# Gated cross-attention and experts: values without padding, merged copies, and small work placed anew

## The chip, the core and the metric

One NeuronCore of a Trainium2 chip runs the whole kernel. Five engines work in parallel, each in the order of its own queue: TensorE (PE, with its weight loads as PEld), VectorE (DVE), ScalarE (ACT), GpSimd (POOL) and SyncE (SP), which here issues most DMAs. They meet through semaphores. The metric is the device time of one launch in microseconds.

## The reference

The input is x, 64 batches of 128 tokens of width 128, and a context of 77 keys per batch. All of it is in float32.

```
x = x + tanh(g_xattn) * attention(layernorm(x), ctx, group_prob = fside, mask)
    # 16 heads of width 8: softmax(q k / sqrt(8) + mask) * group_prob, times v, times wo
x = x + tanh(g_ffn) * experts(layernorm(x))
    # 32 experts of 64 hidden units: sigmoid gates, the 4 largest kept,
    # relu(x keys) * gate, times values, summed
```

## The kernel before

The kernel has an attention part of 64 steps t, one for each batch, and then an expert part of 16 groups of 4 batches. All orders are written out by hand. In an attention step five batches are in work at once: `step(t, ...)` of each engine makes the logits and exponentials of batch t, the sums, the value projection and the weights' transposes of t-1, the products of weights and values of t-2, the addition to x of t-3, and the normalised input of t+3. Steps -3 to 11 and 28 to 31 and 40 on are written out singly (`peeled`), with extra work at their end (`extra(t)`); steps 12 to 27 and 32 to 39 are loops over four steps.

The 77 keys are split into 64 main keys (`KMAIN`) and 13 remaining ones (`KREM`). Two heads, an even and an odd one, share the 128 partitions of a transposed weight matrix. What each engine does in a step, by line:

- TensorE: projection of q and k (L399, L400), logits (L379, L386, L391), output projection of t-3 (L474), transposes of heads 8 to 15 (L425), values (L408 for the remaining keys, L412 for the main ones), products of weights and values (L456, in three rounds over four strips of 32 columns), transposes of `wmain` (L435), then `xn`, `wrem` and `rexp` (L489, L492, L494).
- ScalarE: copy of four transposed weight blocks (L680), the normalised input (L686), k and q (L691, L694), two copies of 256 columns out of bank 6 (L700 for `wrem`'s transposes, L704 for those of `xn` and `rexp`), eight heads' exponentials one by one with their sums (L673), in their middle the widening of the 16 reciprocals to 128 columns (`rexp`, L712), and the exponential of the other eight heads in one (L718).
- VectorE: sums of eight heads (L951), negated maxima (L959, L976), reciprocals (L966), addition to x (L971), weights times group_prob (L983), subtraction of the maxima for heads 8 to 15 (L995), values plus bias (`vmain` L1002, `vrem_m` L1004), and the division (`oT`, L1010); L718 waits for L995.
- GpSimd: `wmain` (L1273), `wrem` in two operations (L1280), `vrem` (L1289), `kblk`, the keys laid out by heads (L1294), the mask (L1298), `xb` (L1302), then in most steps one or two operations that split the experts' weights into two float16 parts (L1312 to L1316).

For L412 the weights of v are laid out with zeros: a strip of 32 columns for each pair of heads has 8 columns filled for each half of the partitions, 256 columns in all (`wv_st`, `bv_st`), so that L1002 writes a complete `vmain` with its zeros.

Beside these run the layer norms' statistics. The fifth slice of them, 44 columns, is turned into means and reciprocal roots by GpSimd in `normal_part(4, k)`, k = 0 to 3, at the end of steps 28 to 31: 9, 5, 4 and 5 operations of 44 elements, most of which wait for the one before. ScalarE waits for the result at the end of step 31. VectorE computes scale factors for the float16 weights at the end of step 6 (`scales`, L1028 to L1045, nine operations), and the gates of the first expert group at the end of steps 47 to 52 (`gates` to `gates_kept`).

SyncE issues the loads of a step in one order: the mask once the mask two batches before is used, group_prob, the context, and group_prob transposed once L983 is done.

Of the kernel before, what the change touches and what calls it, by code (L numbers as in the profile page):

```python
# [31 lines left out]
P = 128  # L32
# [38 lines left out]
W1_COLS = 4 * HALF * STRIP // 2 + HALF * STRIP + 5 * P  # L71
# [4 lines left out]
def build(nc, x, ctx_in, fside, mask, w0_in, w1_in, eyes_in, late_w, keys, values, fsideT, out, gates_dram):  # L76
    with ExitStack() as stack:
# [19 lines left out]
        wv_st = w1[:, 0:2 * HALF * STRIP].rearrange("p (e c) -> p e c", e=2)  # L97
        bv_st = w1[:, 2 * HALF * STRIP:3 * HALF * STRIP]
        wv_sb, wo_sb, remmask, bv_rows, bo_rows = (w1[:, 3 * HALF * STRIP + k * P:3 * HALF * STRIP + (k + 1) * P] for k in range(5))
# [39 lines left out]
        ct = sb("ct", [P, 2, 2 * P])  # L139
# [10 lines left out]
        wmain, wrem = sb("wmain", [P, HALF // 2, P]), sb("wrem", [P, 2, P])  # L150
        wT = sb("wT", [P, 2, 10, P])
# [73 lines left out]
        def steps(eng, step, extra, early=lambda i, j: None, late=lambda i, j: None):  # L225
# [15 lines left out]
            peeled(MID * UNROLL, (MID + 1) * UNROLL)  # L241
            looped(MID + 1, LAST // UNROLL, late)
            peeled(LAST, B)
# [113 lines left out]
        def _(pe):  # L357
# [10 lines left out]
            def step(t, p, used, slot, used4):  # L368
# [25 lines left out]
                def project_qk(u, up, slot, loads):  # L394
# [4 lines left out]
                    pe.matmul(o[:, 0:P], wq_sb[:], ct[:, up, 0:P], start=True, stop=True)  # L399
# [243 lines left out]
        def _(act):  # L643
# [22 lines left out]
            def step(t, p, used, slot, used4):  # L666
# [42 lines left out]
                if batch(t - 1):  # L709
# [117 lines left out]
        def _(dve):  # L827
# [365 lines left out]
            def extra(t):  # L1193
# [28 lines left out]
                if t == GATED:  # L1222
                    gates(0)
# [266 lines left out]
```

## Time and profile before

| | |
|---|---|
| median of 3 runs | 725.35 us (725.23 to 725.37) |
| profiled execution | 726.28 us |
| its span, first to last instruction | 724.50 us |
| granted clock of TensorE, mean | 0.995 |
| busy: PE / DVE / ACT / POOL | 695.5 / 601.3 / 537.7 / 589.5 us |

In the profile's slices ScalarE falls from nine tenths to about half at some 370 us; there the attention part ends. TensorE is at nine tenths or more nearly throughout. Start times are read from the timeline as the start of an instruction; its busy time includes its latency, so two neighbours on one engine may overlap, and the cost of one in its engine's queue is better read from start to start.

### The profile page before, as it was taken

What the parts mean: (1) busy time and instruction counts of PE and PEld (TensorE: products, weight loads), DVE (VectorE), ACT (ScalarE), POOL (GpSimd) and SP (SyncE); (2) the same over time, 40 slices, a digit from 0 to 9 for tenths busy, and PEclk for the clock granted to TensorE, in tenths of its full rate; (3) what the DMA queues carried; (4) which work ended last, traced back from release to release, by engine and by line L of the source; (5) the groups of instructions that cost most, each with busy time, mean ns of one, the idle gap of its engine ahead of it and who ended that gap; (6) DMA issues with size and microseconds to landing.
All of it is one profiled execution on the core that took longest, in us unless ns stands there. A gap on an engine that the chain in (4) does not pass through costs nothing.

```text
span 724.5 us, 21832 instructions
## 1 busy us (share of the span) xinstructions
PE 695.5 (96%) x5988; PEld 427.4 (59%) x5988; DVE 601.3 (83%) x1547; ACT 537.7 (74%) x1923; POOL 589.5 (81%) x881
## 2 busy tenths in 40 slices
PE   5898999999899999999999999999999999999997
PEld 4666777777677776677654444444444444444443
DVE  7899999998899999999978989776667776677753
ACT  5698999999899998999946555555555555655543
POOL 2668988889988989978868887887887887888885
PEclk9899999999999999999999999999999999999999
DMA  9422222222222222236408887998888988888983
GB/s 348 158 61 56 68 68 71 61 73 58 59 69 66 66 69 59 61 101 180 131 1 185 189 201 196 224 225 198 196 194 205 228 212 191 201 199 201 235 201 91
DMA packets 69703, 102.44 MB, mean 141 GB/s; under 512 B 16896, under 2 KB 52096, under 8 KB 69120
## 3 DMA queue, kind: packets, MB, share of 16 engines
q1 hardware_dynamic: 68624, 96.99, 54.3%
q10 hardware_dynamic: 1008, 4.59, 1.6%
q8 instruction: 34, 0.56, 0.3%
q14 instruction: 37, 0.30, 0.1%
HBM read 96.31 MB, written 5.24 MB: 140 GB/s over the span
## 4 chain that ended last, share of the span: by engine, by line
PE 57%; ACT 20%; DVE 10%; issue 6%; POOL 3%; DMA 2%; ACTq 1%; POOLq 0%; DVEq 0%; SPq 0%
ACT soft L673 12%; PE ps L572 8%; PE ps L573 7%; PE ps L574 7%; PE ps L588 7%; PE ps L590 7%; PE ps L589 7%; ACT xn L686 2%; PE ps L456 2%; DMA mask_in<-in_mask 2%; PE ps L379 2%; PE ps L435 1%; DVE negmax L976 1%; ACT qT L694 1%; ACT wT L680 1%
## 5 line engine op out<-in xcount | busy, mean ns | idle before, releaser
L1324 POOL TENSOR_TENSOR hid_lo<-hid,hid_hi 128x512 f16<-128x512 f32 x256 | 292.8, 1159 | 59.8 <-ACT hid_hi L772 48.1
L772 ACT CAST hid_hi<-hid 128x512 f16<-128x512 f32 x256 | 156.6, 617 | 152.2 <-DVE hid L1117 152.0
L1117 DVE SCALAR_TENSOR_TENSOR hid<-ps,gates_wide 128x512 f32<-128x512 f32 x256 | 176.1, 689 | 90.3 <-PE ps L574 65.6
L673 ACT ACTIVATE soft<-ps,negmax 128x77 f32<-128x77 f32 x512 | 169.4, 406 | 14.3 <-DVE negmax L959 13.8
L673 ACT ACTIVATION_READ_ACCUMULATOR soft<-ps,negmax 128x1 f32 x512 | 140.3, 286 | 0.0
L1273 POOL TENSOR_TENSOR wmain<-soft,prob_g 128x512 f32<-128x512 f32 x64 | 75.9, 1187 | 41.5 <-ACT soft L673 41.2
L572 PE MATMUL ps<-x_hi,keys_hi 128*128 128x512 f16 x256 | 97.2, 380 | 0.9 <-DVE x_all L971 0.9
L588 PE MATMUL ps<-hid_hi,values_hi 128*128 128x512 f16 x256 | 97.1, 379 | 0.2 <-POOL hid_lo L1324 0.2
L590 PE MATMUL ps<-hid_lo,values_hi 128*128 128x512 f16 x256 | 97.2, 380 | 0.0
L589 PE MATMUL ps<-hid_hi,values_lo 128*128 128x512 f16 x256 | 97.2, 380 | 0.0
L573 PE MATMUL ps<-x_lo,keys_hi 128*128 128x512 f16 x256 | 97.1, 379 | 0.0
L574 PE MATMUL ps<-x_hi,keys_lo 128*128 128x512 f16 x256 | 97.1, 379 | 0.0
L959 DVE TENSOR_REDUCE negmax<-ps 128x4 f32<-128x308 f32 x128 | 55.1, 473 | 9.4 <-PE ps L391 8.6
L1294 POOL TENSOR_TENSOR kblk<-kT,w 128x308 f32<-128x308 f32 x64 | 45.1, 704 | 21.6 <-DMA mask_in<-in_mask 11.2
L995 DVE TENSOR_TENSOR soft<-ps,negmax 128x308 f32<-128x308 f32 x128 | 54.7, 470 | 0.0
L379 PE MATMUL ps<-kblk,qT 32*128 32x308 f32 x512 | 51.9, 474 | 2.6 <-ACT soft L673 1.7
L976 DVE TENSOR_REDUCE negmax<-ps 128x4 f32<-128x308 f32 x128 | 54.4, 467 | 0.0
L951 DVE TENSOR_REDUCE sums<-soft 128x8 f32<-128x616 f32 x64 | 50.4, 788 | 4.2 <-ACT soft L718 1.6
L718 ACT ACTIVATE soft<-soft 128x616 f32<-128x616 f32 x64 | 49.0, 766 | 0.1
L1280 POOL TENSOR_TENSOR wrem<-soft,prob_g 128x104 f32<-128x104 f32 x128 | 48.2, 397 | 0.0
L435 PE MATMUL ps<-w,wmain 128*128 128x128 f32 x256 | 42.1, 288 | 2.5 <-DVE x_all L971 1.6
L680 ACT COPY wT<-ps 128x512 f32<-128x512 f32 x64 | 39.6, 618 | 6.3 <-PE ps L435 4.9
(188 smaller groups left out, 1523.2 us busy)
## 6 DMA issues: line engine op xcount, KB each, us to landing
gates_wide<-gates_dram SPq DMA_DIRECT2D x256, 256.0 KB, 7.3
mask_in<-in_mask SPq DMA_DIRECT2D x64, 128.0 KB, 2.1
ctxT<-in_ctx SPq DMA_DIRECT2D x64, 102.5 KB, 2.0
probT<-in_fsideT SPq DMA_DIRECT2D x64, 64.0 KB, 2.0
out<-keys_raw SPq DMA_DIRECT2D x16, 256.0 KB, 7.8
prob_g<-in_fside SPq DMA_DIRECT2D x64, 38.5 KB, 1.8
x_all<-in_x SPq DMA_DIRECT2D x1, 1280.0 KB, 16.1
keys_raw<-in_keys ACTq DMA_DIRECT2D x1, 1024.0 KB, 11.0
```

The costliest lines, as they stand in the source:

```text
L379: pe.matmul(ps[:, bank_lg[r], 0:4 * KEYS], qT[rows, p, :], kblk[rows, p].rearrange("p a b -> p (a b)"), start=True, stop=False)
L572: pe.matmul(o, keys_hi[:, w], x2_hi[:, p, :], start=True, stop=False)
L573: pe.matmul(o, keys_hi[:, w], x2_lo[:, p, :], start=False, stop=False)
L574: pe.matmul(o, keys_lo[:, w], x2_hi[:, p, :], start=False, stop=True).then_inc(u_done, 1)
L588: pe.matmul(o, values_hi[:, w], hid_hi[:, s, :], start=(f == 0), stop=False)
L589: pe.matmul(o, values_lo[:, w], hid_hi[:, s, :], start=False, stop=False)
L590: pe.matmul(o, values_hi[:, w], hid_lo[:, s, :], start=False, stop=(f == BLOCKS - 1)).then_inc(down_done, 1)
L673: v = act.activation(soft[:, p, h * KEYS:(h + 1) * KEYS], ps[:, bank_lg[r], (h - 4 * r) * KEYS:(h - 4 * r + 1) * KEYS], ACT.Exp, bias=negm ...
L772: act.copy(hid_hi[:, f % RING, :], hid[:, f % LAG, :]).then_inc(hhi_ready, 1)
L1117: dve.scalar_tensor_tensor(hid[:, f % LAG, :], ps[:, bank_u[f % UP], :], 0.0, gates_wide[:, f, :], ALU.max, ALU.mult).then_inc(hid_ready, 1)
L1273: pool.tensor_tensor(wmain[:].rearrange("p c (e k) -> p c e k", e=2), pairs(0)[:, :, KREM:KREM + P].rearrange("p c (e k) -> p c e k", e=2) ...
L1324: pool.tensor_tensor(hid_lo[:, f % RING, :], hid[:, f % LAG, :], hid_hi[:, f % RING, :], ALU.subtract).then_inc(hlo_ready, 1)
```

## The change

- The weights and biases of v are stored without zeros: L412 has 64 columns for each half instead of 256. `vmain` is set to zero once before the steps, and VectorE adds the bias in two operations, one for each half of the partitions, which write only the filled places. The weights' tile `w1` shrinks from 1408 to 832 columns.
- `ct` is gone: the transposes of `xn` and `rexp` go into two more blocks of `wT`, and one copy of 512 columns takes the place of L700 and L704.
- `rexp` is made by GpSimd, behind the mask and ahead of `xb`, as a product with ones; ScalarE's L712 is gone.
- `wrem` is made by one operation of 208 elements, which waits for the exponentials of all heads.
- The slice of 44 columns is worked off by GpSimd in `normal_slice(4, k)`, two operations a step, in steps 28 to 39 (`root_square` and `root_step` hold the operations of the old `root_better`); ScalarE waits at the end of step 40. Steps 28 to 63 are all written out singly.
- Six of the nine scale operations leave step 6 and run one a step in steps 28 to 33; they and the gates' operations stand between L995 and the `vmain` additions (`beside`) and no longer at the end of the step.

The diff, cut to its core:

```diff
-W1_COLS = 4 * HALF * STRIP // 2 + HALF * STRIP + 5 * P
+VCOLS = HALF * DH
+W1_COLS = 3 * VCOLS + 5 * P
...
-        wmain, wrem = sb("wmain", [P, HALF // 2, P]), sb("wrem", [P, 2, P])
-        wT = sb("wT", [P, 2, 10, P])
+        wmain, wrem = sb("wmain", [P, HALF // 2, P]), sb("wrem", [P, HALF * KREM + P])
+        wT = sb("wT", [P, 2, 12, P])
+        xnT, rexpT = wT[:, :, 10, :], wT[:, :, 11, :]
...
-                        last = pe.matmul(ps[rows, bank_v, 0:HALF * STRIP], ctxT[:, slot, KREM:KREM + KMAIN], wv_st[:, e, :], start=True, stop=True)
+                        last = pe.matmul(ps[rows, bank_v, 0:VCOLS], ctxT[:, slot, KREM:KREM + KMAIN], wv_main[:, e, :], start=True, stop=True)
...
-                        pe.transpose(ps[:, bank_c, m * P:(m + 1) * P], wrem[:, m, :], ident[:])
+                        pe.transpose(ps[:, bank_c, m * P:(m + 1) * P], wrem[:, m * HALF * KREM:m * HALF * KREM + P], ident[:])
...
-                if batch(t - 2):
-                    after(act, oT_ready, t - 3)
-                    act.copy(wT[:, p, 8:10, :].rearrange("p c k -> p (c k)"), ps[:, bank_c, 0:2 * P])
...
                 if batch(t + 2) or batch(t - 2):
+                    if batch(t - 2):
+                        after(act, oT_ready, t - 3)
                     after(act, qk_done, min(t + 1, B) if isinstance(t, int) else t + 1)
-                    cols = slice(0 if batch(t + 2) else P, 2 * P if batch(t - 2) else P)
-                    act.copy(ct[:, p, cols], ps[:, bank_c, 2 * P + cols.start:2 * P + cols.stop]).then_inc(ct_copied, 1)
+                    cols = slice(0 if batch(t - 2) else 2, 4 if batch(t - 2) else 3)
+                    act.copy(wT[:, p, 8 + cols.start:8 + cols.stop, :].rearrange("p c k -> p (c k)"),
+                             ps[:, bank_c, cols.start * P:cols.stop * P]).then_inc(ct_copied, 1)
                 if batch(t):
                     after(act, rsum_ready, t - 1)
                     after(act, w_ready, t - 1)
                     exponentials(0)
-                if batch(t - 1):
-                    act.wait_ge(rsum_ready, t)
-                    after(act, ct_done, t + 3)
-                    act.copy(rexp[:], rsum[:, q, :, None].broadcast_to([P, H, DH])).then_inc(rexp_ready, 1)
...
-                if t == MID * UNROLL + 3:
+                if t == LAST:
                     act.wait_ge(norm_ready[4], 1)
...
+            dve.memset(vmain[:], 0.0).then_inc(zeroed, 1)
...
                     v.then_inc(shifted, 1)
+                beside(t)
                 if batch(t - 1):
                     dve.wait_ge(v_done, t)
                     after(dve, pv_done, t - 1)
-                    dve.tensor_tensor(vmain[:, q, :], ps[:, bank_v, 0:HALF * STRIP], bv_st[:], ALU.add).then_inc(vmain_ready, 1)
+                    if isinstance(t, int) and t == 1:
+                        dve.wait_ge(zeroed, 2)
+                    spots = lambda v: v.rearrange("p (g h d) -> p g h d", h=2, d=DH)
+                    for e in range(2):
+                        rows = slice(KMAIN * e, KMAIN * e + KMAIN)
+                        v = dve.tensor_tensor(free_dims(vmain[rows, q, DH * e:DH * e + 1], (2 * STRIP, HALF // 2), (STRIP + 2 * DH, 2), (1, DH)),
+                                              spots(ps[rows, bank_v, 0:VCOLS]), spots(bv_main[rows, :]), ALU.add)
+                    v.then_inc(vmain_ready, 1)
                     after(dve, vrem_ready, t - 2)
                     dve.tensor_tensor(vrem_m[:, q, :], ps[:, bank_v, HALF * STRIP:HALF * STRIP + P], remmask[:],
                                       ALU.mult).then_inc(vremm_ready, 1)
...
-                dve.tensor_scalar(unscale_w[:].bitcast(I32), magn_exp[:], float(-(SCALED_EXP << 23)), None,
-                                  ALU.add).then_inc(unscale_ready, 1)
-                dve.wait_ge(scale_ready, 1)
...
+            def scales_late(k):
+
+                if k == 0:
+                    dve.tensor_scalar(unscale_w[:].bitcast(I32), magn_exp[:], float(-(SCALED_EXP << 23)), None,
+                                      ALU.add).then_inc(unscale_ready, 1)
...
+            def beside(t):
+
+                if not isinstance(t, int):
+                    return
+                if MID * UNROLL <= t < MID * UNROLL + 6:
+                    scales_late(t - MID * UNROLL)
...
-                    for m in range(2):
-                        if m == 1:
-                            pool.wait_ge(exp_done[1], t)
-                        v = pool.tensor_tensor(wrem[:, m, 0:HALF * KREM].rearrange("p (c e k) -> p c e k", e=2, k=KREM),
-                                               free_dims(pairs(m), (PAIR, HALF // 2), (KREM + P, 2), (1, KREM)),
-                                               prob_g[:, q, None, None, KMAIN:KEYS].broadcast_to([P, HALF // 2, 2, KREM]), ALU.mult)
-                    v.then_inc(w_ready, 1)
+                    pool.wait_ge(exp_done[1], t)
+                    pool.tensor_tensor(wrem[:, 0:H * KREM].rearrange("p (c e k) -> p c e k", e=2, k=KREM),
+                                       free_dims(soft[:, q, :], (PAIR, HALF), (KREM + P, 2), (1, KREM)),
+                                       prob_g[:, q, None, None, KMAIN:KEYS].broadcast_to([P, HALF, 2, KREM]), ALU.mult).then_inc(w_ready, 1)
...
+                if batch(t - 1):
+                    pool.wait_ge(rsum_ready, t)
+                    after(pool, ct_done, t + 3)
+                    pool.tensor_tensor(rexp[:], rsum[:, q, :, None].broadcast_to([P, H, DH]), ones[:].rearrange("p (h d) -> p h d", d=DH),
+                                       ALU.mult).then_inc(rexp_ready, 1)
...
+            def normal_slice(n, k):
+
+                cut, done = slice(NORM_CUTS[n], NORM_CUTS[n + 1]), norm_steps[n]
+                mean_sum, mean_diff, sq_sum, sq_diff, var_eps, half_var, y, sq_mean = (norm_tmp[:, m, cut] for m in range(8))
+                me, qe, mo, qo = (bn_all[:, cut, m] for m in (1, 2, 4, 5))
+                if k == 0:
+                    pool.tensor_tensor(mean_sum, me, mo, ALU.add).then_inc(done, 1)
+                    pool.tensor_tensor(mean_diff, me, mo, ALU.subtract).then_inc(done, 1)
+                if k == 1:
+                    pool.tensor_tensor(sq_sum, qe, qo, ALU.add).then_inc(done, 1)
+                    pool.wait_ge(done, 1)
+                    pool.tensor_scalar(mean_all[:, cut], mean_sum, -0.5, None, ALU.mult).then_inc(done, 1)
+                if k == 2:
+                    pool.wait_ge(done, 3)
+                    pool.tensor_tensor(sq_diff, mean_diff, mean_diff, ALU.mult).then_inc(done, 1)
+                    pool.tensor_scalar(sq_mean, sq_sum, 1.0 / D, EPS, ALU.mult, ALU.add).then_inc(done, 1)
+                if k == 3:
+                    pool.wait_ge(done, 6)
+                    pool.tensor_scalar(sq_diff, sq_diff, 0.25, None, ALU.mult).then_inc(done, 1)
+                    pool.wait_ge(done, 7)
+                    pool.tensor_tensor(var_eps, sq_mean, sq_diff, ALU.add).then_inc(done, 1)
+                if k == 4:
+                    pool.wait_ge(done, 8)
+                    pool.tensor_scalar(half_var, var_eps, -0.5, None, ALU.mult).then_inc(done, 1)
+                    root_guess(n)
+                if k in (5, 7, 9):
+                    root_square(n, (k - 5) // 2)
+                if k in (6, 8, 10):
+                    root_step(n, (k - 6) // 2)
+                if k == 11:
+                    offsets(n)
...
-                if MID * UNROLL <= t < (MID + 1) * UNROLL:
-                    normal_part(4, t - MID * UNROLL)
+                if MID * UNROLL <= t < LAST:
+                    normal_slice(4, t - MID * UNROLL)
```

The calls of the gates' functions move from `extra` to `beside` unchanged.

## Rows read from the trace of the kernel before

**Rows 1.** Windows: stretch, us, busy us of each engine, clock, DMA share, GB/s.

```profile
0.00:20.00 20.00, 12.62 (x62) 9.14 (x63) 14.54 (x75) 10.87 (x38) 6.03 (x20) 0.93 0.95 354
120.00:180.00 60.00, 58.69 (x729) 44.16 (x727) 57.76 (x168) 59.42 (x275) 51.02 (x107) 1.00 0.25 68
400.00:500.00 100.00, 100.00 (x528) 48.70 (x527) 80.29 (x183) 57.90 (x111) 83.34 (x73) 1.00 0.84 202
```

**Rows 2.** Timeline of two attention steps: start us, busy us, engine, line, operation.

```profile
151.18 0.79 ACT L718 ACTIVATE soft<-soft 128x616 f32<-128x616 f32 x1
...
152.88 0.43 ACT L694 ACTIVATE qT<-ps,bias_qs 128x128 f32<-128x128 f32 x1
...
153.46 0.63 PE L425 MATMUL ps<-w,soft 128*128 128x128 f32 x4
...
154.24 0.65 PE L412 MATMUL ps<-w,ctxT 128*64 128x256 f32 x4
...
154.82 0.43 PE L456 MATMUL ps<-wT,vrem 128*32 128x128 f32 x8
...
156.44 0.27 PE L494 MATMUL ps<-w,rexp 128*128 128x128 f32 x1
...
158.14 0.86 DVE L959 TENSOR_REDUCE negmax<-ps 128x4 f32<-128x308 f32 x2
...
160.59 0.86 DVE L995 TENSOR_TENSOR soft<-ps,negmax 128x308 f32<-128x308 f32 x2
...
161.48 0.79 ACT L718 ACTIVATE soft<-soft 128x616 f32<-128x616 f32 x1
```

**Rows 3.** Timeline of the same stretch, ScalarE's copies and what follows them.

```profile
151.80 0.64 ACT L680 COPY wT<-ps 128x512 f32<-128x512 f32 x1
...
153.13 0.45 ACT L700 COPY wT<-ps 128x256 f32<-128x256 f32 x1
...
153.64 0.43 ACT L673 ACTIVATE soft<-ps,negmax 128x77 f32<-128x77 f32 x1
...
154.85 0.42 ACT L712 COPY rexp<-rsum 128x128 f32<-128x128 f32 x1
...
155.04 0.46 ACT L673 ACTIVATE soft<-ps,negmax 128x77 f32<-128x77 f32 x1
```

**Rows 4.** Timeline of the same stretch, VectorE's values.

```profile
156.20 0.42 DVE L1002 TENSOR_TENSOR vmain<-ps,w 128x256 f32<-128x256 f32 x1
...
156.53 0.28 DVE L1004 TENSOR_TENSOR vrem_m<-ps,w 128x128 f32<-128x128 f32 x1
```

**Rows 5.** Timeline of the same stretch, GpSimd.

```profile
152.59 0.74 POOL L1280 TENSOR_TENSOR wrem<-soft,prob_g 128x104 f32<-128x104 f32 x2
...
153.29 0.45 POOL L1289 TENSOR_TENSOR vrem<-vrem_m,bv_rem 128x128 f32<-128x128 f32 x1
...
153.70 0.70 POOL L1294 TENSOR_TENSOR kblk<-kT,w 128x308 f32<-128x308 f32 x1
```

**Rows 6.** Timeline of ScalarE: line 718 of steps 28 and 40.

```profile
171.78 0.79 ACT L718 ACTIVATE soft<-soft 128x616 f32<-128x616 f32 x1
...
237.14 0.79 ACT L718 ACTIVATE soft<-soft 128x616 f32<-128x616 f32 x1
```

**Rows 7.** Timeline of GpSimd in step 29: two operations of the statistics.

```profile
178.29 0.26 POOL L1360 TENSOR_TENSOR norm_tmp<-norm_tmp 128x44 f32<-128x44 f32 x1
178.63 0.28 POOL L1362 TENSOR_TENSOR norm_tmp<-norm_tmp 128x44 f32<-128x44 f32 x1
```

**Rows 8.** Timeline of VectorE: end of step 6, start of step 7.

```profile
57.19 0.15 DVE L1034 TENSOR_SCALAR unscale_w<-magn_exp 128x3 int32<-128x3 int32 x1
...
58.67 0.78 DVE L951 TENSOR_REDUCE sums<-soft 128x8 f32<-128x616 f32 x1
```

**Rows 9.** Groups by line and form: busy us, mean ns of one.

```profile
L1080 DVE TENSOR_TENSOR ps<-ps,best 128x128 f32<-128x128 f32 x15 | 4.4, 290 | 0.0
...
L1080 DVE TENSOR_TENSOR hid<-hid,best 128x128 f32<-128x128 f32 x1 | 1.3, 1271 | 0.0
```

More of the change, by code:

```diff
@@ L96, in build @@
         bias_q, bias_k, gates_in, headmask = (w0[:, 3 * P + f:3 * P + l] for f, l in ((0, 1), (1, 2), (2, 4), (4, 8)))
-        wv_st = w1[:, 0:2 * HALF * STRIP].rearrange("p (e c) -> p e c", e=2)
-        bv_st = w1[:, 2 * HALF * STRIP:3 * HALF * STRIP]
-        wv_sb, wo_sb, remmask, bv_rows, bo_rows = (w1[:, 3 * HALF * STRIP + k * P:3 * HALF * STRIP + (k + 1) * P] for k in range(5))
+        wv_main = w1[:, 0:2 * VCOLS].rearrange("p (e c) -> p e c", e=2)
+        bv_main = w1[:, 2 * VCOLS:3 * VCOLS]
+        wv_sb, wo_sb, remmask, bv_rows, bo_rows = (w1[:, 3 * VCOLS + k * P:3 * VCOLS + (k + 1) * P] for k in range(5))
         eyes = sb("eyes", [P, 4 * (KMAIN + KREM)], F16)
@@ L223, in group, with steps @@
             return 0 <= i < GROUPS if isinstance(i, int) else True
-        def steps(eng, step, extra, early=lambda i, j: None, late=lambda i, j: None):
+        def steps(eng, step, extra, early=lambda i, j: None):
             def peeled(first, last):
@@ L240, in steps @@
             looped(FILL, MID, early)
-            peeled(MID * UNROLL, (MID + 1) * UNROLL)
-            looped(MID + 1, LAST // UNROLL, late)
-            peeled(LAST, B)
+            peeled(MID * UNROLL, B)
             return lambda t: peeled(t, t + 1)
@@ L398, in project_qk @@
                     o = ps[:, bank_d, :]
-                    pe.matmul(o[:, 0:P], wq_sb[:], ct[:, up, 0:P], start=True, stop=True)
+                    pe.matmul(o[:, 0:P], wq_sb[:], xnT[:, up, :], start=True, stop=True)
                     pe.matmul(o[:, P:P + KWIDE], wk_sb[:], ctxT[:, slot, 0:KWIDE], start=True, stop=True).then_inc(qk_done, 1)
@@ L1009, in step @@
                     after(dve, r_done, t - 2)
-                    dve.tensor_tensor(oT[:], ps[:, bank_v, HALF * STRIP + P:HALF * STRIP + 2 * P], ct[:, p, P:2 * P],
+                    dve.tensor_tensor(oT[:], ps[:, bank_v, HALF * STRIP + P:HALF * STRIP + 2 * P], rexpT[:, p, :],
                                       ALU.mult).then_inc(oT_ready, 1)
@@ L1262, in _ @@
             pool.wait_ge(zeroed, 1)
+            pool.wait_ge(ones_ready, 1)
             pool.wait_ge(first_w, 16)
@@ new lines, in root_square, with root_step @@
+            def root_square(n, k):
+                cut, done = slice(NORM_CUTS[n], NORM_CUTS[n + 1]), norm_steps[n]
+                half_var, y, z = (norm_tmp[:, m, cut] for m in (5, 6, 7))
+                pool.wait_ge(done, 10 + 4 * k)
+                pool.tensor_tensor(z, y, y, ALU.mult).then_inc(done, 1)
+                pool.wait_ge(done, 11 + 4 * k)
+                pool.tensor_tensor(z, z, half_var, ALU.mult).then_inc(done, 1)
+            def root_step(n, k):
+                cut, done = slice(NORM_CUTS[n], NORM_CUTS[n + 1]), norm_steps[n]
+                y, z = (norm_tmp[:, m, cut] for m in (6, 7))
+                pool.wait_ge(done, 12 + 4 * k)
+                pool.tensor_scalar(z, z, 1.5, None, ALU.add).then_inc(done, 1)
+                pool.wait_ge(done, 13 + 4 * k)
+                pool.tensor_tensor(rstd_all[:, cut] if k == 2 else y, y, z, ALU.mult).then_inc(done, 1)
@@ L1428, in split_in_loop @@
                 split_part(i - 2, bass.ds((i - 2) * P, P), j)
-            run = steps(pool, step, extra, early=split_in_loop, late=split_in_loop)
+            run = steps(pool, step, extra, early=split_in_loop)
             run(B)
@@ L1463 @@
     wv_heads, bv_heads = (inputs[n].reshape(-1, H, DH) for n in ("L0_xattn_wv_k", "L0_xattn_wv_b"))
-    wv_strips = np.zeros((D, 2, HALF, 4, DH), np.float32)
-    bv_strips = np.zeros((2, HALF, 4, DH), np.float32)
-    for m in range(HALF):
-        for e in range(2):
-            wv_strips[:, e, m, 2 * (m % 2) + e] = wv_heads[:, 2 * m + e]
-            bv_strips[e, m, 2 * (m % 2) + e] = bv_heads[0, 2 * m + e]
+    wv_even_odd = np.concatenate([wv_heads[:, e::2].reshape(D, VCOLS) for e in range(2)], axis=1)
+    bv_even_odd = np.concatenate([np.tile(bv_heads[:, e::2].reshape(1, VCOLS), (KMAIN, 1)) for e in range(2)])
     headmask, remmask, restart, eyes = shape_constants()
@@ L1474 @@
                   column("L0_xattn_wk_b"), rows("g_xattn"), rows("g_ffn"), headmask]
-    attn_cols = [wv_strips.reshape(D, 2 * HALF * STRIP), np.repeat(bv_strips.reshape(2, HALF * STRIP), KMAIN, axis=0),
+    attn_cols = [wv_even_odd, bv_even_odd,
                  inputs["L0_xattn_wv_k"], inputs["L0_xattn_wo_k"], remmask, rows("L0_xattn_wv_b"), rows("L0_xattn_wo_b")]
```

25 lines of the change are left out of this document (15 added, 10 removed).

## The prediction

> **What bounds the kernel now.** I read the table of windows first, then the timeline of ordinary attention steps, then the starts of line 718 over the whole attention part, then single groups.
>
> The windows [rows 1] show two parts with different limits. From 400 to 500 us TensorE is busy 100.00 of 100.00 us: the expert part is bound by TensorE, and the change touches nothing in it. From 120 to 180 us no engine is at 100%, and three are close: ScalarE 59.42 of 60, TensorE 58.69, VectorE 57.76, GpSimd 51.02. One attention step takes 5.15 us there (line 718, one instruction a step, starts at 151.18 and two steps later at 161.48, so 10.30 us for two [rows 2]). GpSimd's 51.02 of 60 are 4.38 us of a step of 5.15.
>
> ScalarE is the obvious suspect, since it hardly idles. But [rows 2] show a closed chain of two steps that goes through ScalarE only briefly. Line 718 starts at 151.18. ScalarE's queue reaches qT (L694) at 152.88, done at 153.31; TensorE's L425, which overwrites the bank that qT is read from, starts 0.15 later at 153.46. From there TensorE works through L408, L412 (154.24), L456 (154.82), L435, the transposes and the next projection to the next step's logits; VectorE's first maximum (L959) starts on them at 158.14; its own line of work runs to L995 at 160.59, which with 0.86 ends at 161.45, and line 718 starts at 161.48, 0.03 later. Nothing in this chain waits for anything outside it. It goes through neither the copy of rexp nor the two copies L700 and L704. So a faster ScalarE alone gives nothing here; the change pays in ordinary steps only where it shortens this chain, and that is at L412.
>
> **Part 1, unpadded values (TensorE).** The two matmuls of L412 stream 64 columns each where they streamed 256. L412 to L456 takes 0.58 us [rows 2], for four records: two passes, in each of which the two halves run side by side. Cost per streamed column: I estimate from the 256-column passes (busy 0.65 in all, 0.58 to the next group) that some 0.43 is streaming and 0.15 change of weights. A quarter of the columns leaves 0.11 + 0.15 = 0.26, so 0.32 is saved. Bounds: 0 if what stands ahead of L456 were issue and semaphores, 0.43 if only streaming counted; I take 0.32. The chain of two steps becomes 10.30 - 0.32 = 9.98, one step 4.99. The next limits: ScalarE (part 2) at 4.90 and VectorE just under 5.0 (part 3). So 4.99, a gain of 0.16 a step.
>
> How many steps run like this? By line 718 those at 5.15 are steps 13 to 28, 41 to 43 and about 12 more after 43 outside the gate steps: 31 in all. 31 x 0.16 = 4.96; I take 4.6, as in 16 of them VectorE also has two statistics a step and stands within 0.02 of the new limit.
>
> **Part 2, ScalarE's copies.** Gone is rexp: 154.85 to 155.04, 0.19 us of the queue. The two 256-wide copies L700 and L704 take 153.13 to 153.64 = 0.51; one 512-wide copy has a busy time of 0.64 (L680) against 0.45, so it takes about 0.25 + 0.19 = 0.44 to 0.46 [rows 3]. ScalarE needs 5.15 - 0.19 - 0.06 = 4.90 a step. Beside the chain of 4.99 that is worth nothing by itself, but without it ScalarE would stand at its old 5.15 and part 1 would give nothing: this is the cover that part 1 needs.
>
> **Part 3, values on VectorE.** One 128x256 addition becomes two of 64x64. L1002 to L1004 is 0.33 us for 256 elements [rows 4], and the 128-element L1004 is busy 0.28 against 0.42: about 1 ns an element and 0.07 that is fixed start to start, so two of 64 are about 2 x 0.135 = 0.27. Saved 0.06; bounds 2 x 0.09 (saved 0.15) and 2 x 0.20, the cost of a 128-wide one (lost 0.07). It lies between L995 and the next step's sums, where VectorE waits for line 718 anyway, so it is on the path only in steps where VectorE has extra work. The speeding-up is not certain. The Trainium skill (VectorE: DVE Perf Modes, section on the TRN2 errata) says that each instruction pays a fixed latency and gives 120 cycles plus one per element from PSUM at 0.96 GHz, by which many small tiles lose: that would be an estimated 0.39 for the one and 0.38 for the two, no gain, where the rows' start-to-start times give 0.06. By it the sum would be about 0.5 us smaller.
>
> **Part 4, GpSimd.** Two multiplications of 104 elements (152.59 to 153.29, 0.70) become one of 208. From 104 elements at 0.35 and 128 at 0.41 (L1289 to L1294) [rows 5] I take 0.54; bounds 0.45 and 0.70. rexp is new: 128x128 from two inputs like L1289, 0.41. Sum +0.25, so 4.63 a step: under 4.99, hidden. It stands behind kblk and mask16 on GpSimd: kblk starts at 153.70, takes 0.67 to its successor, mask16 0.37, so rexp is there at 153.70 + 1.04 + 0.46 = 155.20. TensorE transposes it (L494) at 156.44 in the trace of before [rows 2]; 0.32 earlier is 156.12. Room: 0.9 us. Behind rexp on GpSimd stand xb and the weight splits, with over a microsecond of room. The first half of wrem no longer runs ahead of line 718, but that is done at 151.97 and wmain only at 152.59, so the added wait ends early.
>
> **Part 5, the chain of statistics.** In steps 28 to 31 GpSimd did 23 small operations in four lots. Line 718 went from 171.78 to 237.14 in the 12 steps 29 to 40: 65.36 us [rows 6], against 12 x 5.15 = 61.80, so 3.6 us were stall. Now there are two operations a step in 12 steps. A dependent one takes 0.34 start to start (178.29 to 178.63) [rows 7], an independent one about 0.28: 0.62 a step. GpSimd is at 4.63 + 0.62 = 5.25, above 4.99, by 0.26; and busy times overlap, so the true surplus may be 0.12. Over 12 steps 1.4 to 3.1. GpSimd can fall behind before anyone feels it: vrem is done at 153.74 and L456 wants it at 154.82 - 0.32 = 154.50, 0.8 of room. Stall left 0.6 to 2.3; I take 1.0. So 12 x 4.99 + 1.0 = 60.9, a gain of 4.5. The wait for the result moves from step 31 to step 40 on ScalarE, behind the last of the operations (step 39).
>
> **Part 6, small work on VectorE.** Six scale operations leave step 6, where VectorE has no idle time: from L1034 at 57.19 to L951 at 58.67, 1.48 us [rows 8]. They come back one a step in 28 to 33, in the gap in which VectorE waits for line 718, and cost nothing. With 0.06 for each of four VectorE-bound steps, and 0.3 MB less of weights in a start in which 354 GB/s flow (0.8 us at most, of which I count 0.6) [rows 1], the start gains 2.3; GpSimd, which has no idle time in steps 8 to 11, takes 0.25 a step back there: 1.0, partly covered. I count 1.7.
>
> The gate operations of steps 47 to 52 move from the end of a step to just behind L995. Alone of its kind, L1080 takes 1271 ns there on data in SBUF against 290 in the expert part [rows 9]; five lines repeat the pattern (1018, 1271, 762, 1216, 807 ns against 290, 290, 424, 283, 280), 3.5 us in all. At their old place they fall beside GpSimd's longest operation, wmain (L1273), which starts as soon as the last exponential is done. Behind L995 they start some 0.7 us earlier (L1002 to the end of L1010 is what they are moved past), mostly before wmain. The Trainium skill (SBUF — State Buffer, section "SBUF: two separate sides") says that a VectorE operation with two SBUF inputs and a GpSimd operation lock each other out for the whole instruction, whichever is first; the trace agrees with 1271 ns against 290. By it VectorE would win the place and GpSimd would pay 0.3. From the rows: between 0, if the gate operations meet the weight splits or a delayed wmain instead, and 3.5. GpSimd is loaded in these steps, to 5.4 us a step on average, so I take 2.6. Tail of attention: two projections of values on the path, 0.3.
>
> **Sum.** 4.6 + 4.5 + 1.7 + 2.6 + 0.3 = 13.7 us. The profiled execution took 726.28 (span 724.50), 0.93 above the median; 726.28 - 13.7 = 712.6 for a profiled one, 725.35 - 13.7 = 711.6 as median. The expert part follows the shift one for one, since TensorE is full in it.
>
> **Rivals.**
> A. GpSimd becomes the bound. For: its step grows from 4.38 to 4.63, to 5.25 with the chain, and to over 5.4 in steps 45 to 51. Against: 0.8 us of room each time. If its lag is felt wherever it has extra work, part 5 gives 1.1 (12 x 5.36, where the operations fall on steps with two weight splits), the gates 0 and the start 1.0: 4.6 + 1.1 + 1.0 + 0.3 = 7.0, 718.4.
> B. The chain of two steps is looser than I read, and ScalarE's 4.90 or less sets the step: another 0.1 to 0.15 in 43 steps, 5.5 us more, 706. For: ScalarE idles so little. Against: 161.45 to 161.48 and 153.31 to 153.46 leave no slack.
> C. Slower: rexp comes too late. Its place is GpSimd behind kblk, which waits for the mask's DMA. Call K the start of kblk after line 718 (2.52 in rows 5: 153.70 - 151.18). rexp is there at K + 1.50, its transpose delays the logits by the rest, and the chain becomes (K + 6.7) / 2 a step: the old 5.15 is reached at K = 3.6, and the whole kernel is slower from K = 4.1 on. With K = 4.2 in all steps it is 5.45: +0.3 in 40 steps, +12, less 8 of the other gains: 729. For: kblk does wait for that DMA in places. Against: K is near 2.5 and the DMA is issued as early as before.
> D. It doesn't do what it says: L412's place is filled by issue and semaphores, and the lots of small operations only spread their cost. 1 us or less of gain: 724.8.
>
> **How the numbers follow.** Forecast 0.63, A 0.16, B 0.10, C 0.06, D 0.05. This kernel's measurements tell 0.2% (1.45 us) from no change. Faster: forecast, A, B and a little of D, 0.90; same 0.04; slower 0.06. Range 706 to 719: it holds the forecast with its bounds, most of A and half of B, and leaves out C, D and the outer parts of A and B.
>
> **What would show it.** Line 718 at 4.97 to 5.03 apart in steps 14 to 28, with L425 still 2.28 behind it; L412 to L456 at 0.26; ScalarE with small waits ahead of line 718. Steps 29 to 40 in about 61 us, with waits of TensorE for vrem towards their end. L1080 near 0.3 us. Wrong would be: 4.9 or less (B), 5.1 or more, TensorE waiting at the transpose of rexp (C), or GpSimd without idle time in ordinary steps (A).

## The result and the profile after

The changed kernel takes 720.93 us (median of 5 runs, 719.78 to 722.38) against 725.36 for the kernel before (5 runs beside it): a ratio of 0.9938, 95% interval 0.9922 to 0.9954. It is faster, by 4.4 us. The forecast was 13.7 us faster, and 720.93 lies outside its range of 706 to 719: the prediction was wrong in size. The profiled execution has a span of 719.3 us.

The line to follow is the second exponential of a step, L718 before and L713 after. These are its starts (us) at six steps, in the two kernels and in the experiments told below. Each column's difference to the one on its left is the time of that stretch.

| kernel | step 12 | 28 | 40 | 47 | 53 | 63 |
|---|---|---|---|---|---|---|
| before | 89.44 | 171.78 | 237.14 | 274.35 | 309.68 | 360.66 |
| after | 91.03 | 173.95 | 235.19 | 271.49 | 304.98 | 355.23 |
| e2, 128-column values | 89.18 | 169.29 | 230.15 | 266.54 | 299.17 | 348.80 |
| e3, rexp on ScalarE | 87.97 | 170.90 | 231.70 | 268.54 | 302.41 | 352.62 |
| e4, both | 86.77 | 168.14 | 229.32 | 266.16 | 298.15 | 348.50 |
| e5, 256-column values | 89.70 | 171.87 | 233.23 | 270.08 | 303.18 | 353.93 |
| e6, rexp on either engine | 87.07 | 167.46 | 227.54 | 263.82 | 296.39 | 346.02 |
| e8, statistics in four lots | 90.91 | 173.76 | 237.93 | 274.40 | 307.89 | 357.19 |
| e11, gate work at the end | 92.34 | 175.17 | 236.42 | 272.40 | 308.42 | 357.70 |
| e15, two 128x64 additions | 90.22 | 169.50 | 230.70 | 266.95 | 299.74 | 349.00 |

Before to after, the start of the attention part lost 1.6 us (1.7 gain forecast), steps 13 to 28 lost 0.6 (2.5 gain forecast), steps 29 to 40 gained 4.1 (4.5 forecast), steps 41 to 47 gained 0.9, steps 48 to 53 gained 1.8 and steps 54 to 63 gained 0.7. The expert part follows one for one.

The windows of the changed kernel, with the columns of [rows 1]:

```profile
0.00:20.00 20.00, 12.32 (x64) 8.95 (x65) 15.03 (x76) 10.89 (x38) 5.85 (x19) 0.90 0.94 352
120.00:180.00 60.00, 56.64 (x752) 45.04 (x756) 59.46 (x186) 58.04 (x259) 52.93 (x103) 1.00 0.25 67
400.00:500.00 100.00, 100.00 (x538) 48.78 (x536) 79.40 (x178) 57.94 (x111) 82.21 (x72) 1.00 0.86 208
```

From 120 to 180 us TensorE and ScalarE went down, as meant, and VectorE went up, from 57.76 to 59.46 of 60. VectorE is now the engine without idle time. Two ordinary steps of the changed kernel (start, busy us, engine, line), to be laid beside [rows 2] and [rows 4]:

```profile
148.03 0.72 ACT L713 ACTIVATE soft<-soft 128x616 f32<-128x616 f32 x1 [0.18 <-DVE soft L991]
...
149.73 0.36 ACT L693 ACTIVATE qT<-ps,bias_qs 128x128 f32<-128x128 f32 x1
...
150.24 0.62 PE L424 MATMUL ps<-w,soft 128*128 128x128 f32 x4 [0.30 <-ACT qT L693]
...
151.02 0.34 PE L411 MATMUL ps<-w,ctxT 128*64 128x64 f32 x4
...
151.28 0.43 PE L455 MATMUL ps<-wT,vrem 128*32 128x128 f32 x8
...
155.07 0.85 DVE L955 TENSOR_REDUCE negmax<-ps 128x4 f32<-128x308 f32 x2
...
157.51 0.85 DVE L991 TENSOR_TENSOR soft<-ps,negmax 128x308 f32<-128x308 f32 x2
...
158.28 0.45 DVE L1004 TENSOR_TENSOR vmain<-ps,w 64x64 f32<-64x64 f32 x2
...
158.39 0.72 ACT L713 ACTIVATE soft<-soft 128x616 f32<-128x616 f32 x1 [0.17 <-DVE soft L991]
...
158.76 0.29 DVE L1008 TENSOR_TENSOR vrem_m<-ps,w 128x128 f32<-128x128 f32 x1
```

Two steps take 10.36 us, 5.18 each, where 4.99 was forecast and 5.15 was before. TensorE did what was predicted: L411 to L455 is 0.26 us. But it now waits (0.30 for qT), and so does ScalarE (0.17 to 0.18 for L991). The pair of additions of L1004 occupies 158.28 to 158.76, 0.48 us, where the padded one took 0.33 and the forecast for two was 0.27.

In the start, this is step 2, GpSimd and then TensorE:

```profile
24.12 0.70 POOL L1312 TENSOR_TENSOR kblk<-kT,w 128x308 f32<-128x308 f32 x1 [5.90 <-DMA mask_in<-in_mask]
24.79 0.40 POOL L1316 TENSOR_SCALAR mask<-mask_in 128x256 f16<-128x256 int32 x1
25.16 0.41 POOL L1321 TENSOR_TENSOR rexp<-rsum,ones 128x128 f32<-128x128 f32 x1
```

```profile
25.62 0.33 PE L493 MATMUL ps<-w,rexp 128*128 128x128 f32 x1 [1.98 <-POOL rexp L1321]
```

kblk waits 5.90 us for the mask's DMA, rexp stands behind it, and TensorE waits 1.98 us for rexp. The wait of kblk is not new (6.09 us in the kernel before, at 24.89); that rexp stands behind it is. That is the mechanism of rival C, in a few steps: here, in two steps near the end (0.28 us at 325.26, 0.83 at 350.55), and in no ordinary step.

### The profile page after: what moved, and what is told of

Its sections match the earlier page's. It is cut to its first block, busy times and chain, and to the rows that moved or that the text cites. A ratio compares the mean times of both kernels' runs of the same rounds, so it can differ in the third digit from the quotient of the medians.

```text
span 719.3 us, 21699 instructions
## 1 busy us (share of the span) xinstructions
PE 678.4 (94%) x5988; PEld 427.9 (59%) x5988; DVE 601.4 (84%) x1612; ACT 525.7 (73%) x1795; POOL 603.1 (84%) x881
## 4 chain that ended last, share of the span: by engine, by line
PE 66%; DVE 16%; issue 8%; ACT 3%; POOL 3%; DMA 2%; DVEq 1%; SPq 1%; POOLq 0%; ACTq 0%
PE ps L571 8%; PE ps L573 8%; PE ps L572 8%; PE ps L587 7%; PE ps L589 7%; PE ps L588 7%; PE ps L455 4%; PE ps L378 3%; DVE negmax L972 2%; PE ps L434 2%; PE ps L424 2%; DVE soft L991 2%; DMA ctxT<-in_ctx 2%; DVE negmax L955 2%; DVE wT L979 2%
## 5 line engine op out<-in xcount | busy, mean ns | idle before, releaser
L672 ACT ACTIVATE soft<-ps,negmax 128x77 f32<-128x77 f32 x512 | 159.4, 350 | 13.6 <-DVE negmax L955 12.9
L672 ACT ACTIVATION_READ_ACCUMULATOR soft<-ps,negmax 128x1 f32 x512 | 118.0, 232 | 0.0
L991 DVE TENSOR_TENSOR soft<-ps,negmax 128x308 f32<-128x308 f32 x128 | 54.7, 469 | 0.0
L713 ACT ACTIVATE soft<-soft 128x616 f32<-128x616 f32 x64 | 46.3, 723 | 7.8 <-DVE soft L991 7.5
L424 PE MATMUL ps<-w,soft 128*128 128x128 f32 x256 | 40.5, 282 | 10.6 <-ACT qT L693 8.8
L979 DVE TENSOR_TENSOR wT<-ps,probT 128x512 f32<-128x512 f32 x64 | 43.6, 681 | 0.1
```

What stands on the lines that cost most here:

```text
L672: v = act.activation(soft[:, p, h * KEYS:(h + 1) * KEYS], ps[:, bank_lg[r], (h - 4 * r) * KEYS:(h - 4 * r + 1) * KEYS], ACT.Exp, bias=negm ...
```

## The experiments

The first question was why VectorE's pair takes 0.48 us: the scattered output of the new layout, the number of instructions, or the half of the partitions that each works on.

**e1, the same pair with its output in one piece** (values in wrong places; only its time is read).

```diff
-dve.tensor_tensor(free_dims(vmain[rows, q, DH*e:DH*e+1], (2*STRIP, HALF//2), (STRIP+2*DH, 2), (1, DH)), ...)
+dve.tensor_tensor(vmain[rows, q, 0:VCOLS], ps[rows, bank_v, 0:VCOLS], bv_main[rows, :], ALU.add)
```

> The changed kernel, with the two vmain additions writing 64 neighbouring columns instead of the eight runs of 8 (the values then stand at wrong places and the attention output is wrong; no other work changes). Theory S, that a VectorE instruction costs 0.24 us here whatever it writes: L1004 to L1008 stays near 0.48 us and line 713 stays 5.18 apart in steps 14 to 28. Rival R, that the scattered runs cost: 0.27 us as I predicted, and steps of about 5.0.

720.73 us in one run, steps 13 to 28 at 5.18 but for one of 6.21, and the pair as long as in the changed kernel:

```profile
154.20 0.45 DVE L1004 TENSOR_TENSOR vmain<-ps,w 64x64 f32<-64x64 f32 x2
154.68 0.29 DVE L1007 TENSOR_TENSOR vrem_m<-ps,w 128x128 f32<-128x128 f32 x1
```

The scattered output is not the cause.

**e2, values padded to 128 columns instead of 64, one addition.** Each head's 8 columns lie beside 8 zeros (beside 24 in the 256 columns of before), so both halves of the partitions have one pattern and one 128x128 addition serves them.

```diff
-for e in range(2):  # rows 64e..64e+63, 64 columns
+v = dve.tensor_tensor(free_dims(vmain[:, q, 0:1], (2*STRIP, HALF//2), (STRIP+2*DH, 2), (1, 2*DH)),
+                      spots(ps[:, bank_v, 0:2*VCOLS]), spots(bv_main[:, :]), ALU.add)
```

> The changed kernel with the weights of v laid out in pairs of heads: 128 columns for each half of the partitions, half of them zeros, so that one addition of 128x128 writes vmain in runs of 16. If steps 13 to 28 stand at 5.18 because VectorE is full there (0.48 us for two additions), this gives 5.04: VectorE drops by 0.28 to 4.90 and the chain of two steps through L411 is 9.98 + 0.11 = 10.09. Gain 2.2 us there, 0.28 in each of steps 4 to 7 and in some gate steps, 717 us. Rival: if the chain through L411 sets these steps after all, the longer L411 makes them 5.05 to 5.2 and the time does not fall, 721.

715.8 us (ratio to before 0.9859, 0.9844 to 0.9874). VectorE's rows:

```profile
153.27 0.86 DVE L991 TENSOR_TENSOR soft<-ps,negmax 128x308 f32<-128x308 f32 x2
154.04 0.28 DVE L1002 TENSOR_TENSOR vmain<-ps,w 128x128 f32<-128x128 f32 x1
154.24 0.28 DVE L1006 TENSOR_TENSOR vrem_m<-ps,w 128x128 f32<-128x128 f32 x1
```

Twice the elements in one instruction take 0.20 us, against 0.48 for two. Steps 13 to 28 are at 5.01, and the kernel is 5.1 us faster than the changed one.

**e7, one 128x64 addition; e9 and e15, two of 128x64; e10, one of 64x64 on partitions 0 to 63; e13, one on 64 to 127; e14, the pair with the upper half first.**

```diff
-rows = slice(KMAIN * e, KMAIN * e + KMAIN)
+e7: 128 rows, once       e9, e15: 128 rows, twice
+e10: rows 0:64, once     e13: rows 64:128, once     e14: for e in (1, 0)
```

All but e14 write their output in one piece, as e1 does.

> The changed kernel with a single 128x64 addition in place of the two of 64x64 (so half of the values lie in wrong places; only its time is read). Cost per instruction: about 0.20 us start to start, as the 128x128 one of the paired layout, steps 13 to 28 at 5.00, time near 715. Cost per element (about 1 ns each and 0.07 fixed): 0.14, the price that the prediction gave one of the pair.

> Two additions of 128x64 one after the other in place of the two of 64x64 (values in wrong places; only its time is read). One of 128x64 takes 0.13 us start to start, two of 64x64 took 0.22 and 0.26. If a second instruction is what costs, two of 128x64 take 0.48 too and steps 13 to 28 stand at 5.18; if it is that each works on 64 partitions only, they take 0.26 and the steps 4.96 to 5.0.

> One addition of 64x64, the lower half alone (the upper half's values are left out; only its time is read). If working on 64 partitions costs by itself, it takes 0.22 to 0.26 start to start; if what costs is the change from one half to the other, 0.13 as the 128x64 one.

> One addition of 64x64 on the upper half of the partitions alone (the lower half's values are left out; only its time is read). If an instruction on the upper half costs more by itself, it takes 0.22 to 0.26 start to start; if what costs is the handing over between two instructions on different halves, 0.13, as the lower half alone.

> The pair of additions with the upper half first. If handing over costs, 0.22 and 0.26 in this order too and steps at 5.18. If the upper half costs 0.13 more by itself, the first is the longer of the two (0.26, then 0.13 to 0.22).

Times of one run each, of e7, e9, e10, e13 and e14: 714.94, 713.05, 717.06, 721.98 and 719.24 us. (e10 and e13 hold two stray steps of 7 to 9 us, in both of them steps 2 and 51, so their sum says less than their rows.) VectorE's rows around the addition, from e9, e10, e13 and e14 in this order:

```profile
156.89 0.86 DVE L991 TENSOR_TENSOR soft<-ps,negmax 128x308 f32<-128x308 f32 x2
157.66 0.35 DVE L1002 TENSOR_TENSOR vmain<-ps,w 128x64 f32<-128x64 f32 x2
157.93 0.28 DVE L1005 TENSOR_TENSOR vrem_m<-ps,w 128x128 f32<-128x128 f32 x1
```

```profile
159.13 0.85 DVE L991 TENSOR_TENSOR soft<-ps,negmax 128x308 f32<-128x308 f32 x2
159.90 0.20 DVE L1001 TENSOR_TENSOR vmain<-ps,w 64x64 f32<-64x64 f32 x1
160.03 0.27 DVE L1004 TENSOR_TENSOR vrem_m<-ps,w 128x128 f32<-128x128 f32 x1
```

```profile
156.87 0.85 DVE L991 TENSOR_TENSOR soft<-ps,negmax 128x308 f32<-128x308 f32 x2
157.75 0.23 DVE L1001 TENSOR_TENSOR vmain<-ps,w 64x64 f32<-64x64 f32 x1
158.00 0.29 DVE L1004 TENSOR_TENSOR vrem_m<-ps,w 128x128 f32<-128x128 f32 x1
```

```profile
157.54 0.84 DVE L991 TENSOR_TENSOR soft<-ps,negmax 128x308 f32<-128x308 f32 x2
158.42 0.46 DVE L1004 TENSOR_TENSOR vmain<-ps,w 64x64 f32<-64x64 f32 x2
158.80 0.27 DVE L1008 TENSOR_TENSOR vrem_m<-ps,w 128x128 f32<-128x128 f32 x1
```

Read each fence by start plus busy time. In e10 L991 ends at 159.13 + 0.85 = 159.98, and the lower-half addition starts at 159.90, 0.08 before that end: VectorE's instructions normally overlap. In e13 L991 ends at 157.72 and the upper-half addition starts at 157.75, 0.03 after it; it ends at 157.98, and L1004 starts at 158.00. From L991's start to the vrem_m addition it is 0.90 us in e10 and 1.13 in e13: 0.23 us for nothing but the other half of the partitions, 0.11 ahead of the instruction and 0.12 behind it. In e9 two instructions on all 128 partitions take 0.27 together, with no such gap. In e14 the pair and its lead-in take 1.26, in the changed kernel's order 158.76 - 157.51 = 1.25, in e9 1.04.

Instruction by instruction, the changed kernel's pair and the next start at 158.28, 158.50 and 158.76, those of e14 at 158.42, 158.66 and 158.80: in either order the addition on the upper half starts only when the one ahead of it has ended, and the one behind it waits for its end. So neither the count nor the 64 partitions cost, but the addition that starts at partition 64.

This is not what I had written for "handing over": e13's 0.25 start to start, and e14's 0.24 and then 0.14, are the numbers that I had written for the upper half by itself. The runs leave two readings open, with the same times in all of them: that each change of the starting partition costs, from 0 to 64 and back (an instruction on 128 partitions counts as starting at 0), or that an instruction on the upper half costs on both of its sides. Two in a row that both start at 64 would tell them apart; none was run, and no other VectorE instruction of these kernels works on fewer than 128 partitions.

The Trainium skill states the first reading (VectorE: DVE Perf Modes, section "Two Vector instructions with no wait between them"): an instruction whose input or output starts in another group of 32 partitions than that of the last instruction that used the same memory is held until every earlier VectorE instruction has finished. The four fences agree with it: each instruction that it holds starts within 0.04 us of the end of the one ahead. The runs put the price of such a pair at 0.21 us here (1.25 - 1.04). The rule bore on this change and was not used in the prediction.

**e15, the kernel of e9 again, in five runs.**

> The two additions of 128x64 of before (values in wrong places; only its time is read), now timed in rounds, as the price that the prediction gave the pair (0.27 us, two instructions) in the changed kernel: 713.0 to 714.5, that is 6.5 to 8 us under the changed kernel's 720.9. If the single run of it was a stray, 716 as with the one 128x128 addition.

714.74 us (713.66 to 714.83, 5 runs; ratio to before 0.9839, 0.9826 to 0.9853). Steps 13 to 28 are at 4.955. This is the changed kernel with its pair at the price that the prediction gave it: 6.2 us of the missing 9.3. By the table 5.2 of them are the pair's (0.8 up to step 12, 3.6 in steps 13 to 28, 0.7 in steps 48 to 53, 0.1 between). The other 1.0 lies in steps 54 to 63, where the trace of the changed kernel has its two late waits for rexp, 0.28 and 0.83 us, and that of e15 has none. It does not beat e2's 715.8 by more than the two spread.

**e5, values padded to 256 columns again in the changed kernel.** This undoes parts 1 and 3 alone.

```diff
-pe.matmul(ps[rows, bank_v, 0:VCOLS], ...)
+pe.matmul(ps[rows, bank_v, 0:HALF * STRIP], ...)      # and one 128x256 addition on VectorE
```

> The changed kernel with its values padded again as before: 256 columns a half on TensorE, one 128x256 addition on VectorE. It tells whether TensorE's chain of two steps, on which the prediction rested, is a limit of its own beside VectorE. Chain: the two passes take 0.58 us again instead of 0.26, and steps 13 to 28 stand at 5.15 (10.30 for two) whatever VectorE gains; time 719.5 to 720.5. VectorE alone: the addition takes 0.33 instead of the pair's 0.48, steps at 5.03, time about 716.

720.16 us (ratio 0.9926, 0.9913 to 0.994). Steps 13 to 28 alternate 5.02 and 5.20, 10.22 for two, but for one of 5.55. TensorE and VectorE:

```profile
154.40 0.65 PE L411 MATMUL ps<-w,ctxT 128*64 128x256 f32 x4
154.98 0.43 PE L455 MATMUL ps<-wT,vrem 128*32 128x128 f32 x8
```

```profile
156.31 0.41 DVE L1001 TENSOR_TENSOR vmain<-ps,w 128x256 f32<-128x256 f32 x1
156.65 0.28 DVE L1004 TENSOR_TENSOR vrem_m<-ps,w 128x128 f32<-128x128 f32 x1
```

The time is in the range that I wrote for the chain, and the steps are nearer to the chain's 5.15 than to VectorE's 5.03: 5.11. The chain of two steps through TensorE is real. Its length follows the passes of L411: 10.22 us with 256 columns (L411 to L455 0.58), 10.01 with 128 (0.37, e2), 9.91 with 64 (0.26, e7). From 256 to 128 columns both fall by 0.21, from 256 to 64 by 0.31 and 0.32. So the unpadding of the values is worth nothing as it stands: 720.93 with it, 720.16 without. What TensorE gained, VectorE's held pair took.

**e3, rexp back on ScalarE; e4, that and the 128-column values.**

```diff
+act.copy(rexp[:], rsum[:, q, :, None].broadcast_to([P, H, DH])).then_inc(rexp_ready, 1)   # behind exponentials(0)
-pool.tensor_tensor(rexp[:], rsum[...].broadcast_to([P, H, DH]), ones[...], ALU.mult).then_inc(rexp_ready, 1)
```

> The changed kernel with rexp back on ScalarE at its old place. Theory G, that GpSimd's queue is what took the gain back (rexp behind kblk, which waits for the mask's DMA, in steps 2, 57, 62; GpSimd full in steps 8 to 12 and 29 to 43): step 2 loses its wait of 1.98 us, line 713 of step 12 comes 2 us earlier, steps 29 to 43 take 5.05 instead of 5.10, the waits of 0.28, 0.83 and 0.79 near the end go; steps 13 to 28 stay at 5.18. Sum about 4.5 us, 716.5. Rival A, that ScalarE's queue is the one that matters: 0.19 more in 50 steps, 9 us slower, 730.

> The two edits together: values in 128 columns with one addition, rexp on ScalarE. By both theories their gains add up, with steps 13 to 43 at about 5.05 (the chain of two steps 10.09, ScalarE 5.09 - 0.06): 713 us. If ScalarE is now the bound at its old 5.07 to 5.10, 715. If VectorE's share of the loss was not the additions, no better than the better of the two alone.

e3 took 718.46 us (0.9893, 0.9878 to 0.9908): moving rexp to GpSimd cost 2.5 us as part of this change, though less than I expected from undoing it. The table shows where: step 12 comes 3.1 us earlier, and nothing is won after it. Of the 3.1, 2.0 lie in steps 10 to 12, which take 17.98 us in the changed kernel and in e2, 16.01 in e3 and 16.20 in e4; the rest is in steps 1 to 9, where traces of kernels with the same start differ by 1 us and more (step 12 comes at 91.03 in the changed kernel and at 92.34 in e11, which differs only from step 28 on). e4 took 714.07 (0.983, 0.9817 to 0.9844). Against e2 it wins 2.4 us up to step 12 and loses 1.26 from 12 to 28, where its steps are 5.10 against 5.01. There ScalarE is the limit; from 120 to 180 us and in its queue:

```profile
120.00:180.00 60.00, 58.71 (x762) 45.54 (x761) 59.10 (x174) 60.00 (x274) 50.54 (x95) 1.00 0.25 67
```

```profile
154.80 0.77 ACT L702 COPY wT<-ps 128x512 f32<-128x512 f32 x1
155.27 0.54 ACT L672 ACTIVATE soft<-ps,negmax 128x77 f32<-128x77 f32 x1
```

ScalarE is busy 60.00 of 60. The merged copy takes 0.47 us of the queue where the two took 0.51 [rows 3], so it saves 0.04. With rexp ScalarE needs 5.10 a step. Without the merged copy that is 5.14, and the steps of the kernel before are 5.15. So I take it that ScalarE set them, with the chain at 5.11 just behind.

**e6, rexp on the engine that has room.** 128-column values; rexp on ScalarE in steps 0 to 11 and the even ones from 28 to 42, otherwise on GpSimd.

```diff
+def rexp_on_act(t):
+    return isinstance(t, int) and (t < FILL * UNROLL or (MID * UNROLL <= t < LAST + 4 and t % 2 == 0))
```

> Values in pairs of 128 columns with one addition; rexp on ScalarE in steps 0 to 11 and in the even steps 28 to 42, where GpSimd is full, and on GpSimd in all others, where ScalarE is full. If both engines are limits in their own stretches, this takes the better of both: step 12 at 86.8 as with rexp on ScalarE, steps 13 to 27 at 5.0 as with rexp on GpSimd, steps 29 to 43 at 5.0; time 712.0 to 712.8. If the handing to and fro costs waits of its own, 714 or more.

712.01 us (711.06 to 714.3, 5 runs; ratio 0.9816, 0.9799 to 0.9833): the fastest version by its median (its range meets that of e4), 8.9 us under the changed kernel and 13.7 under the one before. Its steps 29 to 40 take 60.08 us (60.86 in e2), at 5.01 a step.

**e8, the statistics in four lots in steps 28 to 31 again.**

```diff
-if MID * UNROLL <= t < LAST:
-    normal_slice(4, t - MID * UNROLL)
+if MID * UNROLL <= t < (MID + 1) * UNROLL:
+    normal_part(4, t - MID * UNROLL)
```

> The changed kernel with GpSimd's chain of statistics in four lots in steps 28 to 31 again, with the wait for its result in step 31. If the spreading is worth what the traces show (65.36 us for steps 29 to 40 before, 61.24 after), this takes 4 us more: 724.9, slower by 0.5%. If spreading only spreads the cost (rival D), 721 as the changed kernel.

723.52 us (0.9973, 0.9962 to 0.9984), 2.6 slower than the changed kernel; steps 29 to 40 take 64.17 against 61.24, 2.9 more. Rival D is out: spreading the operations removes the stall. I had expected all of the 4.1 us between the traces; the remaining 1.2 is the faster ordinary step behind the lots (4.99 on average in e8's steps 33 to 40, 5.15 before).

**e11, the gate operations and the late scale operations at the end of their steps; e12, the scale operations back in step 6.**

```diff
-beside(t)                                   # e11: called at the end of the step instead
-if MID * UNROLL <= t < MID * UNROLL + 6:    # e12: scales_late(0..5) right behind scales() in step 6
-    scales_late(t - MID * UNROLL)
```

> The changed kernel with the gate and scale operations back at the end of their steps. The changed kernel's second comparison of the gates takes 0.48 us where it took 1.27 before. If the place is what saved this, the comparison is at about 1.2 us again, steps 48 to 53 take 1.8 to 2.6 us more, and the time is 722.7 to 723.5; if they only fell otherwise beside GpSimd because everything moved, the time stays at 720.9.

> The changed kernel with all scale operations in step 6 again. The prediction gave them 1.48 us there; the trace of the changed kernel shows that the three left in step 6 take longer than before, so that only 0.7 was saved: time 721.6, step 12 at 91.7. If 1.48 were right, 722.4 and 92.5.

e11 took 723.1 us (0.9966, 0.9952 to 0.998). Steps 48 to 53 take 36.02 us against 33.49, 2.5 more. The second comparison of the gates, in the changed kernel and in e11 (compare L1080's 1271 ns in [rows 9]):

```profile
283.14 0.48 DVE L1093 TENSOR_TENSOR hid<-hid,best 128x128 f32<-128x128 f32 x1
```

```profile
285.75 1.27 DVE L1092 TENSOR_TENSOR hid<-hid,best 128x128 f32<-128x128 f32 x1
```

The place is what saved it. GpSimd's wmain runs from 285.64 to 286.87 in e11, over the comparison, which ends 0.15 us after it; in the changed kernel wmain starts at 283.94, when the comparison is over. e12 took 721.6 us (0.9944, 0.9929 to 0.9959), and its step from 6 to 7 8.05 against 7.13: the scales are worth 0.9, not 1.48. The time differs by 0.7, within the spread of the runs.

## Why the prediction was wrong, step by step

**What bounds before.** Wrong in the order of two limits that lie close together. The chain of two steps exists, but at 10.22 us (e5), not 10.30. The 5.15 of the ordinary steps was ScalarE's queue, 0.04 a step above the chain (worked out from e4 and e5, not tried by itself). The two conclusions drawn, that ScalarE alone gives nothing much and that both cuts are needed together, follow from these numbers too; neither cut was run alone.

**Part 1, right.** L411 to L455 is 0.26, and the chain without the pair's cost is 9.91 (forecast 9.98).

**Part 2, right in effect.** The merged copy saves 0.04, not 0.06; with rexp gone ScalarE would need 5.10 - 0.19 = 4.91 (forecast 4.90).

**Part 3, the step that failed.** The term "two of 64 are about 2 x 0.135 = 0.27", with bounds up to 0.40, was mis-sized. One addition of 64 elements does take 0.13 (e7, e10), two on 128 partitions 0.27 (e9). On two halves of the partitions it is 0.48, outside the bounds: the one on the upper half starts only when the one ahead of it has ended, and the one behind it only when that has ended. VectorE, which the sum had "just under 5.0", then needs 5.18 in every step with two statistics and takes over the bound. With the term at its forecast price the kernel runs in 714.74 (e15), so this is 6.2 us, 5.2 of them by the traces alone. The bounds were built from instructions that all work on 128 partitions; the trace of before has no VectorE instruction that starts elsewhere.

**Part 4, right in size, wrong in cover.** GpSimd's rexp takes 0.41 and wrem 0.56 from its start to vrem's (forecast 0.54), and in ordinary steps both are hidden (rexp at 151.26, its transpose at 152.90). In the start they are not: in step 2 rexp stands behind the mask's DMA, and in steps 8 to 11 GpSimd has no idle time. What GpSimd takes back in the start, put at 1.0 and counted as 0.6 (2.3 - 1.7), measured 2.4 (e2 to e4) to 3.1 (after to e3), 1.8 to 2.0 of it in steps 10 to 12.

**Part 5, right in its time.** 61.24 us against 60.9. Within it GpSimd, not the chain, sets the pace of every second step: the steps alternate 4.90 and 5.31 with the weight splits, and in e6, where ScalarE makes rexp in the even ones, they are at 4.90 and 5.12, as the ordinary steps before them. Rival A was right about who bounds there and wrong about the price.

**Part 6.** The gates gave 2.5 (forecast 2.6), but in the difference of the two traces only 1.8 shows, since the held pair costs in these steps too. The scales gave 0.9 of 1.48. The 0.6 counted for the smaller weights was not tried. The start as a whole lost 1.6 where 1.7 was to be won: even in e15, with the pair cheap, step 12 comes at 90.22 against a forecast of 89.44 - 1.7 = 87.7. That 2.5 us is the second large part of the miss. The traces give 1.8 or more of it to rexp's place (2.4 in place of 0.6) and 0.6 to the scales; as traces differ by 1 us and more in the first steps, these shares are rough.

Sum: 711.6 forecast + 6.2 (part 3) + 2.5 (start) = 720.3, against 720.93. With the 5.2 us that the traces give the pair it is 719.3. The rest, 0.6 or 1.6, is within the spread of the runs (719.78 to 722.38), late waits for rexp included.

## What to carry to other kernels

Removing padding pays on the engine that streams it only if the engine that unpacks it can still do so in one instruction from one starting partition; here half of the width kept (128 columns, half of them zeros) beats both no padding and all of it. Before a full instruction is split in two by partitions, count what stands in front of and behind the part that starts elsewhere. And an operation moved to an engine with room on average should be placed stretch by stretch: the same rexp costs 0.1 us a step on ScalarE in the ordinary steps and 2.4 us on GpSimd in the first twelve.

## What the runs showed that I had not expected

A VectorE addition of 64 elements takes 0.13 us start to start on 64 or 128 partitions alike; starting it at partition 64 between two that start at 0 adds 0.23 to its stretch of VectorE's queue (e10 to e13).

On ScalarE the busy time is no measure of its place in the queue: the second exponential is busy 0.79 us in the kernel before [rows 2], 0.72 in the changed one and 0.90 in e4, and in all three the next instruction (L680, L679) starts 0.62 after it. What differs from kernel to kernel is only when the record ends. Starts were the safe reading here.

Single steps of some runs are late by about 1 us, in different places (one step in the sixteen from 12 to 28 in e1, e12 and e14, for instance): in e12 kblk waits 2.00 us for the mask's DMA at 106.60, and TensorE 0.53 for rexp behind it at 108.10. With rexp behind kblk on GpSimd such a late mask reaches TensorE by two ways, which fits the wider spread of the changed kernel (2.6 us over 5 runs, 0.1 for e3's four); that it is the cause was not tested.
